# First layer's experts on eight cores: two products in a row per tile, in place of folded and split weights

**Profiler page.** The page is one execution under the profiler, slowest core; times in us unless marked ns, Lnnn a source line. Parts: engine busy times, 40 slices in busy tenths (PEclk is TensorE's granted clock), DMA queues, the critical chain, the costliest instruction groups (busy, mean ns, idle before and its releaser), DMA issues.

```text
span 284.7 us, 6024 instructions; the slowest of 8 cores (274.4 to 284.7 us)
## 1 busy us (share of the span) xinstructions
PE 249.9 (88%) x2194; PEld 204.2 (72%) x2194; DVE 176.2 (62%) x475; ACT 157.7 (55%) x327; POOL 24.5 (9%) x39
## 2 busy tenths in 40 slices
PE   8779799999949968996987999988769899899896
PEld 7647578867738846874775887775458869799895
DVE  0382856887553655764557767885782657748853
ACT  1464656777524654448456355865477534339731
POOL 1470150300000000010001010011010110000000
PEclk9997979999977999998697999997999999999999
DMA  5997889989998953100007029409700000000000
GB/s 142 340 205 206 183 212 254 283 185 221 346 224 198 296 131 100 51 0 2 0 4 230 3 79 362 152 12 351 232 0 3 2 1 2 0 0 2 18 2 18
DMA packets 28684, 35.98 MB, mean 126 GB/s; under 512 B 2800, under 2 KB 20848, under 8 KB 28528
## 3 DMA queue, kind: packets, MB, share of 16 engines
q1 hardware_dynamic: 27920, 34.81, 44.4%
q10 hardware_dynamic: 736, 0.79, 1.1%
HBM read 27.01 MB, written 8.59 MB: 125 GB/s over the span
## 4 chain that ended last, share of the span: by engine, by line
PE 49%; DVE 19%; ACT 9%; DMA 8%; issue 8%; SPq 4%; POOL 2%; DVEq 0%; ACTq 0%
PE bank L874 6%; PE bank L763 6%; PE bank L891 6%; PE bank L784 5%; PE bank L714 5%; PE bank L776 4%; PE bank L842 4%; PE bank L791 4%; DVE probs L1248 4%; DMA wq<-in_L_WqT 3%; DMA scr_rel<-rel 3%; PE bank L806 3%; DMA skew<-scr_rel 2%; PE bank L850 2%; ACT probs L1036 2%
## 5 line engine op out<-in xcount | busy, mean ns | idle before, releaser
L1036 ACT ACTIVATE probs<-probs,small 128x512 f32<-128x512 f32 x64 | 45.8, 717 | 3.9 <-DVE small L1248 3.9
L791 PE MATMUL bank<-const,probs 128*128 128x128 f32 x256 | 39.4, 281 | 3.1 <-ACT probs L1036 1.5
L924 ACT ACTIVATE turned_p<-bank 128x352 f32<-128x352 f32 (+1 forms) x58 | 30.1, 519 | 21.1 <-PE bank L791 21.1
L791 PEld LDWEIGHTS bank<-const,probs 128*128 128x128 f32 x256 | 30.4, 144 | 10.4 <-issue 4.8
L874 PE MATMUL bank<-xT,w 128*128 128x128 f32 x256 | 30.9, 275 | 0.0
L874 PEld LDWEIGHTS bank<-xT,w 128*128 128x128 f32 x256 | 30.1, 192 | 0.2
L1248 DVE CUSTOM_DVE_ANT_0 probs<-bank,skew 128x512 f32<-128x512 f32 x32 | 20.6, 686 | 9.2 <-DMA skew<-scr_rel 6.0
L784 PE MATMUL bank<-wo,wi 128*128 128x256 f32 x64 | 17.2, 422 | 5.7 <-DVE keys L1197 4.0
L1248 DVE CUSTOM_DVE_ANT_0 probs<-bank,mask_f 128x512 f32<-128x512 f32 x32 | 20.7, 687 | 1.9 <-ACT probs L1036 1.2
L806 PE MATMUL bank<-turned_p,values 128*32 128x128 f32 (+2 forms) x512 | 16.6, 275 | 5.8 <-DVE expand L1100 4.3
L1062 ACT ACTIVATE hiddenT<-bank 128x512 f32<-128x512 f32 x16 | 9.5, 596 | 20.8 <-PE bank L874 20.7
(11 more groups left out here) (151 smaller groups left out, 510.3 us busy)
## 6 DMA issues: line engine op xcount, KB each, us to landing
w<-in_w SPq DMA_DIRECT2D x16, 512.0 KB, 7.4
scr_rel<-rel SPq DMA_DIRECT2D x16, 256.0 KB, 4.7
skew<-scr_rel SPq DMA_DIRECT2D x16, 256.0 KB, 5.3
ctx<-in_ctx_T SPq DMA_DIRECT2D x4, 512.0 KB, 10.6
scr_rel<-rel SPq DMA_DIRECT2D x16, 128.0 KB, 4.1
skew<-scr_rel SPq DMA_DIRECT2D x16, 128.0 KB, 4.2
wi<-in_L_WiT SPq DMA_DIRECT2D x8, 256.0 KB, 5.8
wo<-in_L_Wo SPq DMA_DIRECT2D x8, 256.0 KB, 7.0
```

The source lines that it names most:

```text
L791: mm = pe.transpose(to[:, at - first:at + size], probs[u % 6][:, k * P:(k + 1) * P], const[:, C_IDENT:C_IDENT + P])
L924: ins = eng.tensor_copy(to, src) if on_vector(u) else eng.activation(to, src, ACT.Copy)
L1036: act.activation(probs[u % 6][:, :], probs[u % 6][:, :], ACT.Exp, bias=bias, scale=-1.0, accum_out=acc).then_inc(exp_done, 1)
```

**Starting point.**

| | us |
|---|---|
| median of 3 runs (283.4 to 285.04) | 284.66 |
| the profiled execution's own time | 286.52 |
| its span, slowest core | 284.7 |
| busy: TensorE | 249.9 (88%) |
| busy: VectorE | 176.2 (62%) |
| busy: ScalarE | 157.7 (55%) |

**Reference program.**

```python
def _L0_ffn_ref(x, Wr, Wi, Wo):            # E = 8, K = 2, D = 256
    probs = softmax(xf @ Wr)
    topk_p, topk_i = top_k(probs, K)
    ...
    for e in range(E):
        he = xf @ Wi[e]
        hmix = hmix + where(mask[:, :, e], he, 0)
    for e in range(E):
        oe = einsum('tkh,hd->tkd', hmix, Wo[e])
        o = o + where(mask[:, :, e], oe, 0)
    out = sum(o * topk_p, axis=1)

x = x + tanh(g_xattn[0]) * _L0_xattn_ref(_layernorm(x), ctx, ctx, ...)
x = x + tanh(g_ffn[0])   * _L0_ffn_ref(_layernorm(x), Wr, Wi, Wo)
x = x + tanh(g_xattn[1]) * _L1_xattn_ref(_layernorm(x), ctx, ctx, mask, ...)
x = x + tanh(g_ffn[1])   * _L1_ffn_ref(_layernorm(x), ...)
```

**Modification.** The folds go, and with them the folded matrices, their split, and the split of the transposed tokens. In their place eight steps `turn_w` transpose each expert's Wi on TensorE, and ScalarE copies the result out. Each chunk of a tile then has a step `inner`, tokens by Wi for two experts, which ScalarE evicts, and a step `mix`, which multiplies that by Wo; both are in fp32. The values of batch 4 move from the fourth group of units to the third. Wi and Wo are loaded at other times: half of Wi early, where four experts' Wi and Wo were loaded before, the rest of Wi later, and Wo in two parts after that.

```diff
@@ -95,8 +95,8 @@
 
     fillers = {0: both("keys", 1) + both("values", 1) + both("keys", 2) + both("values", 2),
                1: [("load_weights",), ("add_bias",)] + both("keys", 3) + [("split_weights", 1, 0)] + both("values", 3),
-               2: both("keys", 4) + [("fold", e) for e in range(E // 2)] + [("split_weights", 1, 1), ("pair_queries", 1)] + [("fold", e) for e in range(E // 2, E)],
-               3: both("values", 4) + both("keys", 5),
+               2: both("keys", 4) + [("pair_queries", 1)] + [("turn_w", e) for e in range(E)] + [("split_weights", 1, 1)] + both("values", 4),
+               3: both("keys", 5),
                4: both("values", 5) + both("keys", 6),
                5: both("values", 6) + both("keys", 7),
                6: both("values", 7) + [("load_w2",)]}
@@ -110,6 +110,9 @@
         beside[MASK_AT + b] += [("mask", b)]
     beside[0] += [("load_context", 3), ("split_context", 2)]
     beside[SPLIT_3_AT] += [("split_context", 3)]
+    beside[LOAD_WI_AT] += [("load_wi", 1)]
+    for part, at in enumerate(LOAD_WO_AT):
+        beside[at] += [("load_wo", part)]
     beside[FIRST_BLOCK[1]] += [("load_late",)]
     beside[FIRST_BLOCK[1] + FIRST_BLOCK_AT[-1] + 0.5] += [("load_w1",)]
     for after, steps in zip(FIRST_TILE, first):
@@ -135,6 +138,8 @@
 FIRST_BLOCK = [SLOTS * B // TT + PAIRS, SLOTS * B + PAIRS]
 FIRST_BLOCK_AT = [0, 0.5, 1.5, 2.5, 3, 3.5, 4.5, 5.5, 6.5, 7, 8, 9, 9, 9.5]
 SPLIT_3_AT = 6
+LOAD_WI_AT = 14.5
+LOAD_WO_AT = [17.5, 19.5]
 MASK_AT = SLOTS * (B - 1) + 4
 
 FIRST_TILE = [0, 0.5, 1.5, 2.5, 3.5, 4, 5.5, 8, 9, 9.5, 11, 12, 15.5]
...
@@ -174,9 +179,9 @@
 def first_block(t):
 
     one = (t,)
-    steps = [[("project_out", 0, one), ("stats", 1, one)], [("norm", 1, one)], [("turn_x", 1, one)], [("parts_xT", t), ("route", 0, one)],
-             [("gates", 0, one)]]
-    steps += [[("mix", t, c)] for c in range(E // 2)]
+    steps = [[("project_out", 0, one), ("stats", 1, one)], [("norm", 1, one)], [("turn_x", 1, one)], [("route", 0, one), ("inner", t, 0)],
+             [("gates", 0, one), ("inner", t, 1)]]
+    steps += [[("mix", t, c)] + [("inner", t, c + 2)] * (c + 2 < E // 2) for c in range(E // 2)]
     steps[-1].append(("stats", 2, one))
     steps += [[("norm", 2, one)], [("turn_x", 2, one)], [("queries", 1, one)]]
...
@@ -231,7 +236,7 @@
 
 RINGS = {"project": [0, 7], "scores": [1, 2, 3, 4], "turned": [5, 6]}
 GROUPS = {"relative_group": "relative", "scores_group": "scores"}
-FILLS = {"positions": "project", "keys": "project", "values": "project", "fold": "project", "queries": "turned",
+FILLS = {"positions": "project", "keys": "project", "values": "project", "turn_w": "project", "inner": "project", "queries": "turned",
          "project_out": "project", "project_a": "project", "turn_x": "project", "turn_a": "project", "qkv": "project",
          "route": "project", "turn_p": "turned", "weigh": "project",
...
@@ -324,8 +329,7 @@
         at_skew = top[0]
         skew = [place(f"skew{i}", [P, ROWS, L]) for i in range(SETS)]
         at_fold = top[0]
-        wi = [place(f"wi{i}", [P, KC, D]) for i in range(4)]
-        wo = [place(f"wo{i}", [P, KC, D]) for i in range(4)]
+        wiT = [place(f"wiT{e}", [P, KC, D]) for e in range(E)]
         at_wk = top[0]
         wk = place("wk", [P, KC, D])
         wv = place("wv", [P, KC, D])
@@ -369,12 +373,11 @@
         rk_pairs = place("rk_pairs", [P, KC, D], at=at_turned + 10240)
 
 
-        folded_high = place("folded_high", [P, KC, E * D], F32R, at=at_positions)
-        folded_low = place("folded_low", [P, KC, E * D], F32R, at=at_rel)
+        wi = [place(f"wi{e}", [P, KC, D], at=at_positions + 2048 * e) for e in range(E)]
+        wo = [place(f"wo{e}", [P, KC, D], at=at_rel + 2048 * e) for e in range(E)]
         mask_i = place("mask_i", [P, B, L], I32, at=at_fold)
         mask_f = place("mask_f", [P, B, L], at=at_fold)
-        xT_high = place("xT_high", [P, KC, T], F32R, at=at_fold + 8 * 1024)
-        xT_low = place("xT_low", [P, KC, T], F32R, at=at_fold + 10 * 1024)
+        inner = [place(f"inner{i}", [P, 2, KC, P], at=at_fold + (8 + 2 * i) * 1024) for i in range(2)]
         win = place("win", [P, KC, 3 * D], at=at_skew)
         wout = place("wout", [P, KC, D], at=at_skew + 6 * 1024)
...
@@ -538,9 +540,9 @@
             sp.wait_ge(negs_set, 1)
             write_negs(range(SETS))
 
-            def load_expert(e):
-                sp.dma_start(wi[e % 4][:, :, :], chunked(io["L0_WiT"][e])).then_inc(wio_loaded[e % 4], 16)
-                sp.dma_start(wo[e % 4][:, :, :], chunked(io["L0_Wo"][e])).then_inc(wio_loaded[e % 4], 16)
+            def load_wi(part):
+                for e in range(part * E // 2, (part + 1) * E // 2):
+                    sp.dma_start(wiT[e][:, :, :], chunked(io["L0_WiT"][e])).then_inc(wiT_loaded[part], 16)
 
             for step in STEPS:
                 kind = step[0]
@@ -555,8 +557,15 @@
                     sp.dma_start(wq[:, :, :], chunked(io["L1_WqT"])).then_inc(wq_loaded[1], 16)
                     sp.dma_start(wo0[:, :, :], chunked(io["L0_WoT"])).then_inc(out_loaded, 16)
                     sp.dma_start(router0[:, :, :], chunked(io["L0_Wr"])).then_inc(out_loaded, 16)
-                    for e in range(4):
-                        load_expert(e)
+                    load_wi(0)
+                elif kind == "load_wi":
+                    load_wi(step[1])
+                elif kind == "load_wo":
+
+                    if step[1] == 0:
+                        wait_relative_out(sp)
+                    for e in range(step[1] * E // 2, (step[1] + 1) * E // 2):
+                        sp.dma_start(wo[e][:, :, :], chunked(io["L0_Wo"][e])).then_inc(wo_loaded, 16)
                 elif kind == "load_wk":
 
                     sp.wait_ge(kv_split, 1)
@@ -564,12 +573,8 @@
                 elif kind == "values" and step[1:] == (B - 1, 1):
                     wait_filled(sp, step)
                     sp.dma_start(wv[:, :, :], chunked(io["L1_WvT"])).then_inc(wv_loaded[1], 16)
-                elif kind == "fold":
-                    e = step[1]
-                    if e + 4 < E:
-                        wait_filled(sp, step)
-                        load_expert(e + 4)
-                    elif e == E - 1:
+                elif kind == "turn_w":
+                    if step[1] == E - 1:
 
                         wait_filled(sp, step)
...
@@ -775,14 +780,14 @@
                             for i, (rows, w) in enumerate(terms):
                                 mm = pe.matmul(to[:, k * D:(k + 1) * D], rows[:, c, at:at + P], w[:, c, :],
                                                start=(c + i == 0), stop=(c == KC - 1 and i == len(terms) - 1))
-                elif kind == "fold":
+                elif kind == "turn_w":
                     e = step[1]
-                    pe.wait_ge(wio_loaded[e % 4], 32 * (e // 4 + 1))
+                    pe.wait_ge(wiT_loaded[2 * e // E], 16 * E // 2)
                     wait_free(pe, step)
                     for half in range(KC):
                         for c in range(KC):
-                            mm = pe.matmul(to[:, half * D:(half + 1) * D], wi[e % 4][:, c, half * P:(half + 1) * P],
-                                           wo[e % 4][:, c, :], start=(c == 0), stop=(c == KC - 1))
+                            mm = pe.transpose(to[:, half * D + c * P:half * D + (c + 1) * P], wiT[e][:, c, half * P:(half + 1) * P],
+                                              const[:, C_IDENT:C_IDENT + P])
                 elif kind == "turn_p":
                     u = step[1]
                     wait_exponentials(pe, u)
@@ -829,18 +834,29 @@
                         for c in range(KC):
                             mm = pe.matmul(to[:, t * E:(t + 1) * E], rows[:, c, t * P:(t + 1) * P], w[:, c, :],
                                            start=(c == 0), stop=(c == KC - 1))
+                elif kind == "inner":
+                    t, ch = step[1:]
+                    if ch == 0:
+                        wait_drained(pe, ("turn_x", 1, (t,)))
+                        wait_drained(pe, ("turn_w", E - 2))
+                        wait_drained(pe, ("turn_w", E - 1))
+                    wait_free(pe, step)
+                    for i in range(2):
+                        for half in range(KC):
+                            at = (i * KC + half) * P
+                            for c in range(KC):
+                                mm = pe.matmul(to[:, at:at + P], wi[2 * ch + i][:, c, half * P:(half + 1) * P], xT[1][:, c, t * P:(t + 1) * P],
+                                               start=(c == 0), stop=(c == KC - 1))
                 elif kind == "mix":
                     t, ch = step[1:]
                     if ch == 0:
-                        pe.wait_ge(xT_split, t + 1)
-                        wait_drained(pe, ("fold", E - 2))
-                        wait_drained(pe, ("fold", E - 1))
-                    wait_free(pe, step)
```

(45 more changed lines are left out.)

**Estimate beforehand.** TensorE was taken to bound the kernel where the change acts. Work of +5.8 us, less 1.7 and about 3 given back, left +1.1; 1.5 more was added for the thinned stretch and new evictions: 287.0 us, range 281.0 to 292.0.

**After the run.** Change in run time: +0.99%.

The changed kernel takes 287.35 us (median of 20 runs), the kernel before 284.58 us in as many; the ratio is 1.0099, with a 95% interval of 1.0064 to 1.0134. It is slower by about 1%. In some executions the cores of one die run at a lower granted clock and take longer; the ratios, and the single times given for the experiments, leave these out, and where too few others were left for an interval an experiment is read by stages.

The account below looks back on a forecast made before the run.

Parts of the forecast that it names:

- TensorE's work grows by 5.8 us: Whole change on TensorE: 19.5 us of added chunks plus 3.5 us of transposes, less 17.2 us of folds.
- The added chunks: Both tiles' mixes: eight chunks, each 1.38 us before and 3.8 us after, add 19.5 us to TensorE.
- the removed folds: Stretch from 83 to 112 us: removing the folds takes 17.2 us off TensorE's work.
- The blocks of both tiles pay in full: Both tiles' mixes: the work moves to two stretches that TensorE fills; at 155 to 172 us it works all 17.
- Between the blocks TensorE's idle time might absorb the additions: At 122 to 155 us, 5.6 us of TensorE idling absorb most of the first tile's added products; part of reaching about 280 us.
- 1 MB less of early weights gives back about 3 us of a wait behind a skew load: Ahead of the folds: with 1 MB less loaded earlier, about 3 of the 4.0 us behind the skew load return.
- In the emptied stretch 1.5 us are lost, since others pace it: Former fold stretch: TensorE keeps some 14 us of work, ScalarE about 16; 1.5 us lost, waits on new evictions included.
- VectorE's 5.5 us of subtractions were largely hidden: Fold stretch: VectorE's 5.5 us of subtractions were largely hidden; TensorE's wait for them counted as only 1.7 us.

**Why the prediction was right in time, and which steps missed.**

The forecast was 287.0 us, 2.3 above the 284.66 that stood for the kernel before; its terms add up to +2.6. Measured are 287.35 us against 284.58, slower by 2.8 (ratio 1.0099). The direction and the size came out, but in part by luck: the two largest terms were off by 2.5 us each and offset each other, the waits that the change removes were taken for hidden, and the clock, which costs both kernels about the same, was left out.

The main cause: TensorE does more work in stretches that it fills. A chunk of two experts for one tile costs 3.51 us in place of 1.38, eight chunks 17.0 us more, and TensorE's folds (14.7 us at full clock) are replaced by only 3.5 us of transposes, so that 5.8 us are added. With half of the inner products left out, 7.1 us of TensorE's work, and nothing else changed, the stretch from the first transposes to the end took 192.0 us against 198.0; it was 193.1 before the change. That single cut takes the whole loss of that stretch away.

- **TensorE's work grows by 5.8 us.** Right as a sum, by luck, from two terms that were off the same way. The added chunks were put at 19.5 us from the second layer's experts and measure 17.0; the removed folds at 17.2 us from their busy time and are worth 14.7 at full clock. The first is a matter of how it is counted: the busy time of a group also holds the end of the last instruction of each row, beside which the next group already runs. Sixteen instructions of an inner product take 1.78 us in the chain, and 1.96 by the busy time of their group (15.7 us for 128), close to the experts' price. The folds' 17.2 us were read on a core whose granted clock was 0.77 there: sixteen instructions of a fold took 3.67 us where the clock was full, and the eight behind the long wait alone 3.75. On cores with a clock of 1.00 the folds' busy time is 15.1.
- **The blocks of both tiles pay in full.** Right. Ten more products in each mix of the kernel before, 18.5 us of work, made that kernel's stretch from the first fold to the end 18.5 us longer, and TensorE was busy for 18.70 of 18.70 us and 19.80 of 19.80 us of the two blocks.
- **Between the blocks TensorE's idle time might absorb the additions.** This was given as the strongest way to a faster kernel, and it did not happen. On core 4 the stretch from the last mix of the first tile to the first of the second, before and then after (us; busy of PE, PEld, DVE, ACT, POOL; granted clock, DMA share, GB/s):

```profile
115.60:146.20 30.60, 25.02 (x285) 20.30 (x285) 20.12 (x66) 20.38 (x51) 1.56 (x4) 1.00 0.17 55
```

```profile
112.70:146.90 34.20, 28.61 (x304) 23.40 (x302) 20.98 (x71) 20.67 (x51) 1.57 (x4) 0.95 0.19 50
```

  TensorE idles 5.6 us in both. The idle time stands at waits on the units' chain (after the change 2.2 us for ScalarE's exponentials and 2.8 for VectorE's steps), and work that stands before or behind them in the same queue doesn't fill it.
- **1 MB less of early weights gives back about 3 us of a wait behind a skew load.** Right for the wait; a gain in the kernel's time isn't shown. Before the change the folds waited there for 0 to 4.0 us, 4.0 on the slowest core, and from the last weighting ahead of them to the first fold the cores took 9.3 us (median); after it, to the first transposes, all took 7.6. With that 1 MB loaded early again it was 10.2, and VectorE waited for the skew load 4.7 us in place of 1.3 (core 1). But the kernel's time did not part the two, as the cores reach that point at times that differ by up to 9 us.
- **In the emptied stretch 1.5 us are lost, since others pace it; VectorE's 5.5 us of subtractions were largely hidden.** Missed, in two ways. With the folds' products alone removed from the kernel before, and the split kept, only 4.5 of 11.2 us came back on the way to the first mix: TensorE waited for VectorE, and its granted clock fell to 0.72 to 0.85. In the changed kernel the split is gone too, and inner products and values fill the room, and the way falls from 28.2 to 21.3 us at a clock of 1.00. The subtractions were not hidden. TensorE's waits for them before the change (core 4, from 79 to 107 us: us in total, times, longest) are 3.6 us at three lines, of which the prediction counted the first:

```profile
PE bank L784 <- DVE folded_low L1289: 1.7, 2, 1.5
PE bank L842 <- DVE folded_low L1289: 1.2, 1, 1.2
PE bank L806 <- DVE folded_low L1289: 0.7, 1, 0.7
```

  With a pass of VectorE of that size put back into the changed kernel, the way to the first mix took 27.3 us in place of 21.3, in part by waits and in part by a clock of 0.81 to 0.88.

The account, on two cores that kept a granted clock of 1.00 throughout, core 2 before and core 3 after, from the first fold or transpose to the end (columns as above):

```profile
84.32:274.93 190.61, 169.03 (x1616) 142.51 (x1616) 127.63 (x366) 109.46 (x231) 8.18 (x20) 1.00 0.28 84
```

```profile
85.69:281.22 195.53, 175.52 (x1726) 151.38 (x1724) 121.19 (x354) 113.24 (x237) 7.82 (x20) 1.00 0.29 88
```

The change costs 4.9 us there: TensorE's busy time grows by 6.5 and its idle time falls by 1.6. The 6.5 are the 5.8 of work and 0.7 that no run parts. Of the idle time 1.3 us go on the way to the first mix, where the 3.6 us of waits for the subtractions are replaced by others, of which 1.2 us are for ScalarE's copies of the turned weights. The clock costs both kernels about as much: before the change the way to the first mix took 28.2 us by the median and 26.5 on the cores that kept 1.00, and after it the stretch between the tiles took 34.5 us by the median and 32.9 on the core that kept it. With the 1.7 us of the wait ahead of the first fold, the median core loses 3.2 us from the last weighting ahead of it to the end, beside the 2.8 of the kernel's time. The two slowest cores of the changed kernel's profile, 6 and 7, take 22.3 and 22.7 us to the first mix in place of 21.3; 0.7 and 0.4 of that are a wait for the load of Wo. No run loads Wo earlier.

The price of a product in fp32 follows from the same lines: eight instructions of 256 columns, four products, took 1.73 us, 1.69 ns for a column, while six products of 512 columns in fp32r took 1.38 us, 0.45 ns for a column. The Trainium skill, "FP8 and Floating Point Precision", section "TensorE Precision Notes", says that true fp32 takes four passes through the array; the trace agrees, with 3.8 times the time of fp32r for a column.

**What to carry to other kernels.**

Three passes of a split type over a folded matrix cost four fifths of one fp32 product here (1.38 against 1.73 us), so two fp32 products in a row take 2.5 times TensorE's time (3.51 us); whether the fold is worth its own time depends on how many tokens share it, and with two tiles it was. Price a stretch from a chain line at full clock with no wait before it, and not by a group's busy time: that came out 10% higher for the inner products (1.96 against 1.78 us), and higher still for the folds, on a core with a lower clock. A second pass of evictions through a ring of two banks was on the path here, and it showed as several small waits at different lines, to be added up by releaser. Where cores reach a stretch at times that differ by more than the effect, measure from an instruction just ahead of it and not from the start: so read, the wait behind the skew load showed on every core, and by the start of the execution it did not.

**What the hardware showed beyond that.**

The granted clock fell behind a gap of TensorE, but not on every core that had the gap. In the changed kernel the values no longer stand behind the first tile's mixes, and on core 4 TensorE is idle from 120 to 122 us; then its clock is 0.50 of full speed, the level of 1.2 in place of 2.4 GHz, and it is back at 1.00 from 126 us on (windows of 2 us, columns as above):

```profile
118.00:120.00 2.00, 1.46 (x12) 1.05 (x10) 2.00 (x9) 1.21 (x5) 0.00 (x0) 1.00 0.00 0
120.00:122.00 2.00, 0.00 (x0) 0.00 (x0) 1.49 (x6) 1.90 (x5) 0.00 (x0) 0.98 0.04 8
122.00:124.00 2.00, 1.83 (x20) 1.45 (x24) 0.00 (x0) 2.00 (x8) 0.00 (x0) 0.50 0.00 0
124.00:126.00 2.00, 2.00 (x36) 1.64 (x29) 0.79 (x3) 1.27 (x4) 0.00 (x0) 0.67 0.00 0
126.00:128.00 2.00, 2.00 (x20) 1.26 (x20) 0.54 (x1) 1.24 (x3) 0.00 (x0) 1.00 0.00 0
```

One core of eight, core 3, kept 1.00 from the last mix of the first tile on, and its stretch to the second tile took 32.9 us against a median of 34.5. Yet TensorE waited on it at the same places and as long: 0.48 and 2.23 us, beside 0.49 and 2.23 on core 4. In two other kernels that also have the values moved, the one with all of Wi loaded early and the one with VectorE's pass put back, four and five cores kept 1.00 there. What decides it stays open.
